# Moving score masks and normalizations between TensorE, ScalarE and VectorE in a graph attention layer

**Profiler page.** One profiled execution on the slowest core, in us unless ns is written; L12 is line 12 of the kernel. 1 busy time (PEld: TensorE's weight loads), 2 busy tenths in 40 slices (PEclk: granted clock), 3 DMA queues, 4 the chain that ended last, 5 costly groups with the idle time before them and its releaser, 6 DMA issues.

```text
span 669.5 us, 13160 instructions
## 1 busy us (share of the span) xinstructions
PE 643.9 (96%) x3799; PEld 373.0 (56%) x3799; DVE 523.2 (78%) x1448; ACT 572.7 (86%) x1080; POOL 555.1 (83%) x532
## 2 busy tenths in 40 slices
PE   8987999999999999999999999999999999999798
PEld 8653655555555555555555555656565555545354
DVE  4977878888797888878788887888888778778522
ACT  4468999999898999989999998989999898989652
POOL 5227998989988898998989899998989899687982
PEclk9999999999999999999999999999999999999999
DMA  7541643646534364552536464353545434244502
GB/s 228 126 96 54 157 106 98 158 112 163 123 90 117 92 163 112 152 131 88 131 91 158 111 171 116 92 129 84 158 112 143 112 104 96 75 127 111 143 18 79
DMA packets 61062, 79.12 MB, mean 118 GB/s; under 512 B 9152, under 2 KB 35904, under 8 KB 60992
## 3 DMA queue, kind: packets, MB, share of 16 engines
q1 hardware_dynamic: 60992, 78.29, 45.2%
HBM read 19.01 MB, written 8.39 MB: 41 GB/s over the span
## 4 chain that ended last, share of the span: by engine, by line
PE 81%; ACT 6%; issue 4%; DVE 3%; POOL 2%; DMA 2%; SPq 1%; ACTq 0%; POOLq 0%
PE ps_attn L519 17%; PE ps_prob L573 15%; PE ps_job L630 9%; PE ps_max L495 8%; PE ps_job L647 7%; PE ps_prob L569 6%; PE ps_job L640 6%; PE ps_max L573 4%; PE ps_max L532 4%; ACT probsT L879 3%; PE ps_max L602 2%; DVE masked_out L725 2%; DMA stacks<-parts 2%; POOL sums L432 2%; PE ps_job L461 1%
## 5 line engine op out<-in xcount | busy, mean ns | idle before, releaser
L725 DVE CUSTOM_DVE_ANT_0 masked_out<-ps_max,mask 128x512 f32<-128x512 f32 x512 | 323.5, 683 | 26.9 <-PE ps_max L495 26.8
L432 POOL TENSOR_TENSOR sums<-sums,probsT 128x512 f32<-128x512 f32 x248 | 310.3, 1295 | 0.5 <-ACT probsT L879 0.4
L879 ACT ACTIVATE probsT<-ps_prob 128x512 f32<-128x512 f32 x384 | 225.5, 592 | 35.3 <-PE ps_prob L573 29.2
L432 POOL TENSOR_TENSOR sums<-probsT 128x512 f32<-128x512 f32 x128 | 160.8, 1290 | 79.5 <-ACT probsT L879 79.5
L573 PE MATMUL ps_prob<-stacks 98*128 98x512 f32 x384 | 170.3, 444 | 3.6 <-ACT ps_prob L892 3.5
L519 PE MATMUL ps_attn<-probsT,v_sb 128*32 128x512 f32 x1024 | 136.5, 605 | 0.9 <-DVE attnT L792 0.9
L573 PEld LDWEIGHTS ps_prob<-stacks 98*128 98x128 f32 x384 | 72.1, 188 | 114.8 <-ACT ps_prob L892 77.3
L892 ACT ACTIVATE ps_prob<-maskT 128x512 f32<-128x512 f32 x213 | 127.7, 599 | 2.9
L879 ACT ACTIVATE probsT<-ps_max 128x512 f32<-128x512 f32 x128 | 76.4, 597 | 6.2 <-PE ps_max L573 0.9
L892 ACT ACTIVATE ps_max<-maskT 128x512 f32<-128x512 f32 x122 | 72.2, 592 | 7.8 <-DVE row_max L725 7.8
L495 PE MATMUL ps_max<-parts 32*128 32x512 f32 x512 | 68.6, 493 | 10.2 <-ACT probsT L879 7.3
(11 more groups left out here) (118 smaller groups left out, 917.5 us busy)
## 6 DMA issues: line engine op xcount, KB each, us to landing
stacks<-parts SPq DMA_DIRECT2D x384, 128.0 KB, 2.4
y<-in_x_dram SPq DMA_DIRECT2D x16, 512.0 KB, 4.0
out_dram<-y SPq DMA_DIRECT2D x32, 256.0 KB, 2.5
x_in<-in_x_dram SPq DMA_DIRECT2D x15, 512.0 KB, 3.9
adj_raw<-in_adj_dram SPq DMA_DIRECT2D x1, 1024.0 KB, 7.8
stacks<-max_rows SPq DMA_DIRECT2D x64, 8.0 KB, 1.8
x_in<-in_x_dram SPq DMA_DIRECT2D x4, 128.0 KB, 2.1
wq_raw<-in_L_gnn_Wq_dram SPq DMA_DIRECT2D x1, 256.0 KB, 3.8
```

Source lines behind the costliest of these rows:

```text
L432: pool.tensor_tensor(sums[g][:, j, :], first, probsT[k][:, j, :], ALU.add).then_inc(added, 1)
L725: dve.tensor_tensor_reduce(masked_out[i % 2][:, :], ps_max[j][:, :], mask[:, t, :], 1.0, -3e38, ALU.add, ALU.max, row_max[n % DT][:, j, t: ...
L879: act.activation(probsT[k][:, j, :], bank_of(q)[:, :], ACT.Exp).then_inc(probs_ready, 1)
```

**Timings so far.**

| | before |
|---|---|
| median of 3 runs | 672.86 us (671.66 to 672.95) |
| profiled execution, its own time | 671.27 us |
| its span in the profile | 669.5 us |
| PE busy | 643.9 us (96%) |
| ACT busy | 572.7 us (86%) |
| POOL busy | 555.1 us (83%) |
| DVE busy | 523.2 us (78%) |
| PE in the chain that ended last | 81% of the span |
| mask matmuls (L569) | 171 + 6 |
| mask copies on ScalarE (L892) | 213 + 122 |

**Computes.**

```python
h = jnp.maximum(_layernorm(x, axis=-1), 0.0)
q = (h @ Wq + bq).reshape(b, n, H, HD)          # k and v alike
scores = jnp.einsum('bqhd,bkhd->bhqk', q, k) / jnp.sqrt(jnp.float32(HD))
scores = scores + (1.0 - adj)[None, None, :, :] * -1000000000.0
attn = jax.nn.softmax(scores, axis=-1)
out = jnp.einsum('bhqk,bkhd->bqhd', attn, v).reshape(b, n, d)
x = x + out @ Wo + bo
```

**Modification.** The mask of the second tile is written by TensorE in one slot of eight instead of four, that of the fourth in four instead of six. VectorE writes the mask of the first tile in slots 2, 3 and 7 of a batch. ScalarE writes the mask of the third tile ahead of the first exponential in seven slots of eight instead of four. From the batch with index 3 on, VectorE normalizes the input, in other slots. On ScalarE the fourth exponential of the slot before comes first in a slot. In slot 2 of a batch `attend` comes ahead of `quad`; on VectorE the first maximum comes ahead of `low_part` in the other slots. In the first group GpSimd adds one block, not three, and TensorE sums the remaining blocks. The residual has two buffers.

```diff
-    SCALAR_SOON = (1, 4, 5, 6)
-    SCALAR_FOURTH = (1, 5)
-    SCALAR_SECOND = (1, 4, 5, 6)
+    VECTOR_FIRST = (2, 3, 7)
+    SCALAR_SECOND = (1, 2, 3, 4, 5, 6, 7)
+    SCALAR_FOURTH = (0, 1, 5, 7)
+    SCALAR_SOON = (0, 1, 3, 4, 5, 6, 7)
+    VALUES_LEAD = (2,)
...
-        y = sb("y", [P, TT, D])
+        y = [sb(f"y{i}", [P, TT, D]) for i in range(2)]
...
+        def by_vector(q):
+            return not by_matrix(q) and q % G == 0 and q // G % SLOTS in VECTOR_FIRST
...
-            return [SLOTS * (b - 4) + i for i in (6, 7, 7, 8)]
+            return [SLOTS * (b - 4) + i for i in (3, 4, 4, 8)]
...
-            return [SLOTS * (b - 3) + i for i in (6, 6, 7, 8)]
+            return [SLOTS * (b - 3) + i for i in (7, 7, 8, 8)]
...
+        def added_blocks(n):
+            return TT - 1 if 0 < n < GROUPS - 1 else 1
...
             for s in range(FIRST_SLOT, LAST_SLOT):
-                quad(s)
-                attend(s)
+                if s % SLOTS in VALUES_LEAD:
+                    attend(s)
+                    quad(s)
+                else:
+                    quad(s)
+                    attend(s)
...
+                late = s >= 0 and s % SLOTS == H_AT
+                if not late:
+                    turn_h(s)
                 job(s, 1)
                 turn_maxima(s)
+                if late:
+                    turn_h(s)
...
+            def seed_first(s):
+                q = s * G
+                if not 0 <= q < GROUPS * TT * G or not by_vector(q):
+                    return
+                wait(dve, probs_ready, bank_user(q) + 1)
+                dve.tensor_scalar(bank_of(q)[:, :], maskT[:, q // G % TT, :].bitcast(fp32), MASK_SCALE, None,
+                                  ALU.mult).then_inc(seeded_first, 1)
...
+            def norm(b, t):
...
+                dve.tensor_scalar(normed[:, t, :], x_in[b % 2][:, t, :], rstd[:, t:t + 1], shift[:, t:t + 1], ALU.mult,
+                                  ALU.add).then_inc(normed_ready, 1)
...
-                low_part(s)
-                maximum(s, 0)
+                if s % SLOTS in VALUES_LEAD or s < 0:
+                    low_part(s)
+                    maximum(s, 0)
+                else:
+                    maximum(s, 0)
+                    low_part(s)
...
                 low_h(s)
+                seed_first(s + 1)
                 layer_norm(s)
...
-                tiles = list(tiles_at(s, norm_slots))
+                tiles = [(b, t) for b, t in tiles_at(s, norm_slots) if b < 3]
+                exponential(s - 1, 3)
                 high_part(s)
                 take_v(s)
                 seed(s, 0)
-                exponential(s - 1, 3)
                 seed(s, 1)
```

More of the change, by code:

```diff
@@ L165, in gnn_attention @@
         seeded = sem("seeded")
+        seeded_first = sem("seeded_first")
         scores_done = sem("scores_done")
@@ L229, in by_matrix @@
                     or s >= SLOTS * B - MAX_AHEAD)
+        def by_vector(q):
+            return not by_matrix(q) and q % G == 0 and q // G % SLOTS in VECTOR_FIRST
         def seeds(q):
-            return sum(not by_matrix(i) for i in range(q + 1))
+            return sum(not by_matrix(i) and by_vector(i) == by_vector(q) for i in range(q + 1))
         def group_summed(s):
@@ L259, in stats_slots @@
         def stats_slots(b):
-            if b < 4:
-                return [None, [-8] * TT, [2] * TT, [3, 3, 4, 4]][b]
-            return [SLOTS * (b - 4) + i for i in (6, 7, 7, 8)]
+            if b < 5:
+                return [None, [-8] * TT, [2] * TT, [3, 3, 4, 4], [6, 6, 7, 8]][b]
+            return [SLOTS * (b - 4) + i for i in (3, 4, 4, 8)]
         def norm_slots(b):
@@ L289, in maxima @@
             return (s + MAX_AHEAD) * G + max_order(s).index(j) + 1
+        def added_blocks(n):
+            return TT - 1 if 0 < n < GROUPS - 1 else 1
         def adds(n, k, j):
-            return (n * (TT - 1) + k - 1) * G + j + 1
+            return (sum(added_blocks(i) for i in range(n)) + k - 1) * G + j + 1
         block = ctx.enter_context(nc.Block())
@@ L345, in load_residual @@
             def load_residual(b):
-                wait(sp, stored, 32 * b)
-                sp.dma_start(y[:, :, :], x_tiles[b]).then_inc(res_loaded, 16)
+                wait(sp, stored, 32 * (b - 1))
+                sp.dma_start(y[b % 2][:, :, :], x_tiles[b]).then_inc(res_loaded, 16)
             def store(b, n):
@@ L351, in store @@
                 tiles = slice(2 * n, 2 * n + 2)
-                sp.dma_start(out_tiles[b][:, tiles, :], y[:, tiles, :]).then_inc(stored, 16)
+                sp.dma_start(out_tiles[b][:, tiles, :], y[b % 2][:, tiles, :]).then_inc(stored, 16)
             load_x(2)
@@ L376, in _ @@
                 tiles = slice(2 * n, 2 * n + 2)
-                sp.dma_start(out_tiles[B - 1][:, tiles, :], y[:, tiles, :]).then_inc(stored, 16)
+                sp.dma_start(out_tiles[B - 1][:, tiles, :], y[(B - 1) % 2][:, tiles, :]).then_inc(stored, 16)
             sp.wait_ge(stored, 32 * B)
@@ L436, in residual @@
                 pool.wait_ge(c_ready, 1)
-                pool.tensor_tensor(y[:, :, :], y[:, :, :],
+                rows = y[b % 2]
+                pool.tensor_tensor(rows[:, :, :], rows[:, :, :],
                                    c_row[:, :].unsqueeze(1).to_broadcast([P, TT, D]), ALU.add).then_inc(res_ready, 1)
@@ L448, in _ @@
                     inverse_deviation(b + 3)
-                for k in range(1, TT if n < GROUPS - 1 else 2):
+                for k in range(1, added_blocks(n) + 1):
                     for j in range(G):
@@ L528, in add_up @@
                 if n < GROUPS - 1:
-                    wait(pe, added, adds(n, TT - 1, G - 1))
+                    last = added_blocks(n)
+                    wait(pe, added, adds(n, last, G - 1))
+                    wait(pe, probs_ready, (n + 1) * TT * G)
                     guest(s, 3)
-                    for j in range(G):
-                        mm = pe.matmul(ps_max[3][j * HD:(j + 1) * HD, :], ones[:, :], sums[n % DT][:, j, :],
-                                       start=True, stop=True)
+                    for k in range(last, TT):
+                        for j in range(G):
+                            of = sums[n % DT] if k == last else probsT[k]
+                            mm = pe.matmul(ps_max[3][j * HD:(j + 1) * HD, :], ones[:, :], of[:, j, :],
+                                           start=(k == last), stop=(k == TT - 1))
                     mm.then_inc(sums_done, 1)
@@ L570, in unit @@
                 else:
-                    wait(pe, seeded, seeds(q))
+                    wait(pe, seeded_first if by_vector(q) else seeded, seeds(q))
                 pe.matmul(dst[:, :], stacks[g][:KROWS, 1, j, k * P:(k + 1) * P], stacks[g][:KROWS, 0, j, :],
@@ L689, in _ @@
                 unit(s, 1)
-                turn_h(s)
+                late = s >= 0 and s % SLOTS == H_AT
+                if not late:
+                    turn_h(s)
                 job(s, 1)
                 turn_maxima(s)
+                if late:
+                    turn_h(s)
                 unit(s, 2)
@@ L754, in take_out @@
                 wait(dve, res_ready, b + 1)
-                dve.tensor_tensor(y[:, 2 * n:2 * n + 2, :], ps_job[:, :].rearrange("p (t n) -> p t n", n=D),
-                                  y[:, 2 * n:2 * n + 2, :], ALU.add).then_inc(job_taken[j], 1)
+                rows = y[b % 2][:, 2 * n:2 * n + 2, :]
+                dve.tensor_tensor(rows, ps_job[:, :].rearrange("p (t n) -> p t n", n=D), rows, ALU.add).then_inc(job_taken[j], 1)
             def take_last(t):
@@ L761, in take_last @@
                     dve.wait_ge(res_ready, B)
-                dve.tensor_tensor(y[:, t, :], last_bank[t][:, :D], y[:, t, :], ALU.add).then_inc(last_taken, 1)
+                rows = y[(B - 1) % 2][:, t, :]
+                dve.tensor_tensor(rows, last_bank[t][:, :D], rows, ALU.add).then_inc(last_taken, 1)
             def low_h(s):
@@ L806, in aggregate @@
                 dve.bn_aggr(mean_var[b % 2][:, t, :], stats[b % 2][:, t, :]).then_inc(mean_var_ready, 1)
+            def norm(b, t):
+                if t == 0:
+                    wait(dve, rs_step, (b + 1) * STEPS)
+                    for d in range(DT):
+                        wait(dve, h_done[d], b)
+                dve.tensor_scalar(normed[:, t, :], x_in[b % 2][:, t, :], rstd[:, t:t + 1], shift[:, t:t + 1], ALU.mult,
+                                  ALU.add).then_inc(normed_ready, 1)
             def layer_norm(s):
@@ L811, in layer_norm @@
                     aggregate(b, t)
+                for b, t in tiles_at(s, norm_slots):
+                    if b > 2:
+                        norm(b, t)
             def weight_low(w, n):
@@ L877, in exponential @@
                 if j == 0 and n > 0:
-                    wait(act, added, adds(n - 1, max(k, 1), G - 1))
+                    wait(act, added, adds(n - 1, min(max(k, 1), added_blocks(n - 1)), G - 1))
```

(4 more changed lines are left out.)

**Predicted.** TensorE was taken to bound the kernel: 33.2 us of mask matmuls removed, less 2.1 us of added sums, nets 31 us; a quarter given back to waits leaves a 23 us gain, 650 us, range 639 to 662.

**Effect.** New time over old: 1.104, so slower.

| | before | after |
|---|---|---|
| median | 672.35 us (671.66 to 672.95) | 744.06 us (738.79 to 752.58) |
| ratio, 95% interval | | 1.104 (1.094 to 1.114) |
| profiled execution, its own time / span | 671.27 / 669.5 us | 738.79 / 736.9 us |
| mean granted TensorE clock | 0.997 | 0.965 |
| PE busy | 643.9 us (96%) | 654.4 us (89%) |

The change made the kernel a tenth slower. One of the four executions after the change, at a lower granted clock, is in the median and not in the ratio. VectorE's busy time rose by 104 us, where 45 masks and 52 normalizations were expected to add some 30.

The account below looks back on a forecast made before the run.

Parts of the forecast that it names:

- the four normalizations of a batch: On VectorE, from batch 3 on: estimated at 0.9 us per batch, from 427 ns for a 128x512 scaling.
- The mis-sized term: On TensorE: 76 mask matmuls taken off at 437 ns each, 33.2 us, all on its path.
- the new sums: On TensorE, first group of each batch: two more passes of the sums, 2.1 us in all.
- The new waits: On TensorE: other engines at 94 to 95% of the period cost a quarter of the 31 us, leaving 23 us gain.
- the estimated 427: On VectorE: three masks per batch estimated at 1.3 us, from the 427 ns of a 128x512 scaling.
- a batch as 40 us: Period of all engines: a batch fills about 40 us, falling to about 37.9 us with the change.
- The forecast's way to slower: VectorE's 45 first masks late behind maxima, ScalarE's by 0.1 us: some 35 us of waits, about 677 us; slower 0.08.

**Why the prediction was wrong.**

The prediction was 650 us; the kernel took 744 us. Three of its terms were wrong, and the first turned the sign.

**The main cause: VectorE's normalization is held up by GpSimd's run of adds.** The prediction priced the four normalizations of a batch at 0.9 us of VectorE, worked out from a scaling of 128x512 elements that took 427 ns, and let them run beside GpSimd's adds at no cost. They took 82.5 us for 13 batches, 6.3 us a batch. In six of the thirteen batches one of them came while GpSimd added without a break and ended only with GpSimd's run: one started at 120.88 us and took 7.58, and GpSimd's run ended at 128.31. With an equally long statistics instruction (409 ns in the median) in its place, which leaves the normalized tiles out, the kernel took 674.6 us, 1.004 times before instead of 1.104. With GpSimd's run cut and VectorE's instructions as they were, the normalizations fell to 24.5 us. Moving the normalizations to VectorE was enough by itself to make the kernel before 1.125 times as long.

The Trainium skill, in the page "SBUF — State Buffer", section "Who interferes with whom", says that VectorE and GpSimd share a pair of SBUF ports, that `tensor_scalar`, the instruction of the normalization, can be among the VectorE instructions that need it, and that whoever comes second is blocked until the first instruction ends. The trace agrees that VectorE is blocked, but not on how long: GpSimd's adds take 1.3 us each, and the 7.58 us outlasted several adds and the residual's addition.

**How the blocking becomes kernel time.** VectorE works in a fixed order. Behind the blocked normalization stand the next maximum and the low part of a projection. The low part frees the bank for the next projection, so TensorE sat for 6.44 us, and ScalarE and GpSimd came to wait as well. In the 40 us windows in which such a stall ended the granted TensorE clock was 0.91 instead of 1.00; it was 1.00 when VectorE's wait began and 0.50 from 128 to 134 us, right behind TensorE's, where matmuls of 512 columns started 0.43 us apart and not 0.23. Going by the means, 0.965 against 0.995 with the statistics instruction, I estimate that the clock explains at most 22 us (0.030 x 737) of the loss; in these traces it fell behind the stalls.

Batches add up to the whole. From the first add of one batch's second group to that of the next, a batch whose normalization waited for the whole run took 47.6 us (158.54 to 206.10), one whose normalization got in between two adds 41.2 us (294.99 to 336.15), and a batch with the statistics instruction 39.1 us (148.86 to 187.94 in its trace). Six batches were of the first kind and seven of the second: 6 x 8.5 + 7 x 2.1 = 66 us, and the two spans differ by 64.7 us (736.9 and 672.2).

**The mis-sized term: a mask matmul is not worth its told duration.** The prediction took 76 matmuls at 437 ns, 33.2 us, as work on the path. The profile's durations of matmuls overlap: the starts lie 0.23 us apart. With those 76 matmuls issued twice, the kernel before took 12.4 us longer, 0.16 us each (0.12 to 0.18). So the gain to be had was near 12 us (17 by the starts), less 2 us for the new sums, if a matmul taken away gives back what an added one costs.

**The new waits took all of that, not a quarter.** The prediction gave back a quarter of its gain to new waits of TensorE. With the statistics instruction in place of the normalization, so without the blocking, the kernel took 674.6 us, 2.3 us more than before. TensorE was busy for 38.85 of 40 us instead of 39.47, so it had less to do and waited more. VectorE was busy for 36.4 of 40 us instead of 33.4, and its share of the chain rose from 3% to 12%, ScalarE's from 6% to 12%. Which of the changed orders is to blame was not taken apart. The three masks of VectorE in a batch took 676 ns each and not the estimated 427. The prediction also took a batch as 40 us; batches before start 38.8 us apart (147.14 to 185.97), which leaves its shares of the period within a point.

**The forecast's way to slower** was masks that come late behind VectorE's maxima, for 677 us. Slower came true, but not in that way: VectorE's masks took 671 to 695 ns, none stretched, and with them back on ScalarE the kernel took 778 us in a single run. Whether late masks are part of the new waits above was not taken apart.

**What to carry to other kernels.**

Before moving an instruction to VectorE, look at what GpSimd does in the stretch where it will stand, and take its price from a row of the same kind beside a busy GpSimd; here a price from the start of the kernel, where GpSimd works on tiles of 128x4, was wrong by a factor of seven. Read the price of a matmul from the distance of starts, or by issuing it twice, not from the told duration. A long instruction at the median says little: look at the largest, and at what ends when it ends.

**What the runs showed of the hardware.**

A VectorE scaling from SBUF to SBUF with a scale and an offset per row (128x256, 381 ns at least) was stretched to 7,590 ns beside GpSimd's unbroken additions. VectorE's statistics on the same tile, put in the same place beside the additions, stayed at 394 to 427 ns, and its scaling into PSUM, of 128x512, 44 of 45 times beside a busy GpSimd, at 671 to 695 ns. The wait is not for one addition of GpSimd: in six of thirteen batches it lasted to the end of the run, in seven VectorE got in earlier. What decides between the two was not found. With GpSimd's run cut, what remained were waits for one instruction: seven normalizations ended 0.15 to 0.16 us after the residual's addition of 2.4 us.

Doubling 76 matmuls of 512 columns cost 0.16 us each by the medians and 0.22 by the batches of the profiled execution, in a kernel whose TensorE is told as busy for 39.4 of 40 us. That is about the 0.23 us between starts or less, and well under the told 0.39 to 0.44 us.
